# Window expansion by row phase, units loaded one pair sooner, and TensorE's order in the sampling steps

### What does this kernel compute?

```python
# x: (32, 16, 64, 64)
def _L0_conv_ref(x, ...):
    ...                                  # patch attention gives pf, window attention gives diag_scaled, nds, wv
    wfeat = _merge(jnp.einsum('...hnv,...hvd->...hnd', diag_scaled, pfh))
    wf = jnp.einsum('...hnv,...hvd->...hnd', nds, wv)
    wf = wf + _dwconv(wv, conv_w_w, conv_w_b, WN)
    wf = _merge(wf) @ Wout_w             # (32, 4, 1024) @ (1024, 16384)
    wfeat = wfeat + wf
    out = wfeat.reshape(b, WN, WN, WS, WS, C).transpose(0, 5, 1, 3, 2, 4).reshape(b, C, SZ, SZ)
    return out + x
def _L1_conv_ref(x, W_ref, b_ref, W_ws, b_ws):
    off = conv3x3(x, W_ref) + b_ref      # per channel 4 fields of (dy, dx)
    offs = [off, zeros, 2 - off]         # 9 places
    coords = offs + base
    samp = _grid_sample_zeros(x, coords[..., 0], coords[..., 1])     # bilinear, zero outside
    scr = samp.transpose(3, 4, 0, 1, 2).reshape(B, Hh, Ww, Cc, KE)
    out = jnp.einsum('bhwck,ck->bhwc', scr, W_ws) + b_ws
    return out.transpose(0, 3, 1, 2) + x
# L2, L3: conv3x3, relu, conv3x3, + x
```

### What was edited?

- The host lays out the window output weights in whole runs: one row of weights is contiguous in DRAM, 16 KB for each partition, where it was eight pieces of 2 KB a partition.
- The expansion goes through the rows by phase. Four rows of one phase make a tile of y with full 66-pixel lines; VectorE writes the four windows of a row with four operations of 32 partitions, where it wrote them with one of 128. A tile goes out in two stores in which each image and channel is one run of 1056 bytes, where four stores a row had pieces of 132 bytes. The patches' rows are loaded one row at a time in a ring of four, where they were loaded four rows at a time.
- The core's own images for sampling go to a DRAM tensor of their own, in phase order, one run for each image and phase; the load of a pair's image is four transfers, where it was one, and the constants are permuted to fit.
- A unit is loaded one pair before the pair that uses it, and units start at pair 18, where they started at 17. One more unit is left to the last stage.
- In a sampling step TensorE runs line, spread, fold, where it ran spread, line, fold.

```diff
@@ -824,9 +824,8 @@
                                  ).then_inc(slot_loaded[s], 16)
 
 
-            for row, t in enumerate(w_first):
-                sp.dma_start(t[:], w_out[:, row * ROW:(row + 1) * ROW].rearrange("(h p) n -> p h n", p=P)
-                             ).then_inc(w_first_loaded, 16)
+            for n, t in enumerate(w_first):
+                sp.dma_start(t[:].rearrange("p h n -> p (h n)"), w_out[n]).then_inc(w_first_loaded, 16)
             share_values(sp, 0)
 
...
+def rows_by_phase():
+
+    return [line - 1 for r in range(PHASES) for line in range(r or PHASES, WIN_SIDE + 1, PHASES)]
+
+
...
         w = [*w_first, *(sb(f"w{s}", [P, HEADS, ROW]) for s in range(2))]
         RING = len(w)
-        own = [sb(f"own{s}", [P, HEAD_ROWS * ROW]) for s in range(2)]
+        own = [sb(f"own{s}", [P, ROW]) for s in range(OWN_RING)]
         mixed = [sb(f"mixed{s}", [P, ROW]) for s in range(2)]
 
-        y = [sb(f"y{s}", [P, CH, WIN_SIDE + 2]) for s in range(2)]
+        y = [sb(f"y{s}", [WINS // 2 * BATCH, CH, LINES, PAD]) for s in range(2)]
         acc = [ctx.enter_context(nc.psum_tensor(f"exp_acc{s}", [P, ROW], F32)) for s in range(2)]
         w_loaded = [sem(f"w_loaded{s}") for s in range(RING)]
-        own_loaded = [sem(f"own_loaded{s}") for s in range(2)]
+        own_loaded = [sem(f"own_loaded{s}") for s in range(OWN_RING)]
...
         y_stored = [sem(f"y_stored{s}") for s in range(2)]
         acc_done, mixed_done, y_done, sides_zero = sem("acc_done"), sem("mixed_done"), sem("y_done"), sem("sides_zero")
-        ROWS = HEADS * HEAD_ROWS
-        STORED = 16 * WINS
+        STORED = 16 * 2
         windows = patches.rearrange("(b w x) d -> w b (x d)", b=BATCH, w=WINS)
         block = ctx.enter_context(nc.Block())
 
         @block.scalar
         def _(act):
-            for row in range(ROWS):
-                if row % HEAD_ROWS == 0:
-                    h = row // HEAD_ROWS
...
-                if row >= FIRST:
-
-                    since(act, acc_done, row + 1 - RING)
-                    act.dma_start(w[row % RING][:], w_out[:, row * ROW:(row + 1) * ROW].rearrange("(h p) n -> p h n", p=P)
-                                  ).then_inc(w_loaded[row % RING], 16)
+            def load_own(n):
+                row = ORDER[n]
+
+                since(act, mixed_done, n - OWN_RING + 1)
+                act.dma_start(own[n % OWN_RING][:], windows[:, :, row * ROW:(row + 1) * ROW]).then_inc(own_loaded[n % OWN_RING], 16)
+
+            for n in range(FIRST):
+                load_own(n)
+            for n in range(FIRST, ROWS):
+
+                since(act, acc_done, n - RING + 1)
+                act.dma_start(w[n % RING][:].rearrange("p h n -> p (h n)"), w_out[n]).then_inc(w_loaded[n % RING], 16)
+                load_own(n)
 
         @block.tensor
         def _(pe):
-            for row in range(ROWS):
-                s = row % 2
-                if row < FIRST:
+            for n in range(ROWS):
+                s, k = n % 2, n % RING
+                if n < FIRST:
                     pe.wait_ge(w_first_loaded, FIRST * 16)
                 else:
-                    k = row % RING
-                    pe.wait_ge(w_loaded[k], (row // RING + (k >= FIRST)) * 16)
-
-                since(pe, mixed_done, row - 1)
+                    pe.wait_ge(w_loaded[k], (n // RING + (k >= FIRST)) * 16)
+
+                since(pe, mixed_done, n - 1)
                 for h in range(HEADS):
...
 
         @block.vector
         def _(dve):
             for s in range(2):
-                dve.memset(y[s][:, :, 0:WIN_SIDE + 2:WIN_SIDE + 1], 0.0).then_inc(sides_zero, 1)
-            for row in range(ROWS):
-                s, h = row % 2, row // HEAD_ROWS
-                if row % HEAD_ROWS == 0:
-                    dve.wait_ge(own_loaded[h % 2], (h // 2 + 1) * 16)
-                dve.wait_ge(acc_done, row + 1)
-
-                since(dve, y_done, row - 1)
-                at = row % HEAD_ROWS * ROW
-                dve.scalar_tensor_tensor(mixed[s][:], own[h % 2][:, at:at + ROW], kept[:, h:h + 1], acc[s][:],
-                                         ALU.mult, ALU.add).then_inc(mixed_done, 1)
-
-                since(dve, y_stored[s], row // 2 * STORED)
-                dve.wait_ge(mixed_done, row + 1)
-                dve.tensor_tensor(y[s][:, :, 1:1 + WIN_SIDE].rearrange("p h c -> p c h"),
-                                  mixed[s][:].rearrange("p (c h) -> p c h", h=CH),
-                                  xw[:, row * ROW:(row + 1) * ROW].rearrange("p (c h) -> p c h", h=CH), ALU.add
-                                  ).then_inc(y_done, 1)
+                dve.memset(y[s][:, :, :, 0:PAD:PAD - 1], 0.0).then_inc(sides_zero, 1)
+            for n, row in enumerate(ORDER):
+                s, h, t, line = n % 2, row // HEAD_ROWS, n // LINES, n % LINES
+                dve.wait_ge(own_loaded[n % OWN_RING], (n // OWN_RING + 1) * 16)
+                dve.wait_ge(acc_done, n + 1)
+                dve.scalar_tensor_tensor(mixed[s][:], own[n % OWN_RING][:], kept[:, h:h + 1], acc[s][:], ALU.mult, ALU.add
+                                         ).then_inc(mixed_done, 1)
+                if line == 0:
+
+                    since(dve, y_stored[t % 2], t // 2 * STORED)
+                dve.wait_ge(mixed_done, n + 1)
+                for v in range(WINS):
+                    of, to, col = slice(v * BATCH, (v + 1) * BATCH), v // 2 * BATCH, 1 + v % 2 * WIN_SIDE
+                    last = dve.tensor_tensor(y[t % 2][to:to + BATCH, :, line, col:col + WIN_SIDE].rearrange("p h c -> p c h"),
+                                             mixed[s][of].rearrange("p (c h) -> p c h", h=CH),
+                                             xw[of, row * ROW:(row + 1) * ROW].rearrange("p (c h) -> p c h", h=CH), ALU.add)
+                last.then_inc(y_done, 1)
 
         @block.sync
         def _(sp):
             sp.wait_ge(sides_zero, 2)
-            for row in range(ROWS):
-                s = row % 2
-                sp.wait_ge(y_done, row + 1)
-                for v in range(WINS):
-                    right = v % 2
-                    col, line = right * (WIN_SIDE + 1), row + 1 + v // 2 * WIN_SIDE
-                    sp.dma_start(attended[:, line % PHASES, :, line // PHASES, col:col + WIN_SIDE + 1],
-                                 y[s][v * BATCH:(v + 1) * BATCH, :, right:right + WIN_SIDE + 1]).then_inc(y_stored[s], 16)
+            for t in range(TILES):
+                first = ORDER[t * LINES] + 1
+                sp.wait_ge(y_done, (t + 1) * LINES)
+                for v in range(2):
+                    at = (first + v * WIN_SIDE) // PHASES
+                    sp.dma_start(attended[:, first % PHASES, :, at:at + LINES, :].rearrange("b c g w -> b c (g w)"),
+                                 y[t % 2][v * BATCH:(v + 1) * BATCH].rearrange("p c g w -> p c (g w)")).then_inc(y_stored[t % 2], 16)
             for s in range(2):
-                sp.wait_ge(y_stored[s], ROWS // 2 * STORED)
+                sp.wait_ge(y_stored[s], TILES // 2 * STORED)
 
 
...
-                    sp.wait_ge(own_stored, PHASES * 16)
+                    sp.wait_ge(own_stored, 2 * PHASES * 16)
                     sp.wait_ge(stored[0], STORES)
                     sp.wait_ge(shared[0], SHARED)
-                    for to, src in ready.of_pair(0, own, coords):
+                    for to, src in ready.of_pair(0, own_images, coords):
                         sp.dma_start(to, src).then_inc(ready_loaded, 16)
                         loads += 1
...
-    return OWN_CH * per_channel - (per_channel + 1)
+    return OWN_CH * per_channel - (per_channel + 2)
 
...
-
-        return [(self.image[q % 2][:], own[q * PAIR:(q + 1) * PAIR, 1:1 + SIDE, 1:1 + SIDE])]
+    def image_of(self, q, own_images):
+
+        loads = []
+        for i in range(PAIR):
+            n, at = q * PAIR + i, i * SIDE
+            whole = (PHASES - 1) * (SIDE // PHASES)
+            loads.append((self.image[q % 2][at:at + whole, :], own_images[n, 1:PHASES, 0:SIDE // PHASES, 1:1 + SIDE]))
+            loads.append((self.image[q % 2][at + whole:at + SIDE, :], own_images[n, 0, 1:1 + SIDE // PHASES, 1:1 + SIDE]))
+        return loads
 
     def coords_of(self, q, t, at):
...
-                    since(sp, y_done, unit - 1)
+                coming = unit_of(q + 1)
+                if after and coming is not None:
+
+                    since(sp, y_done, coming - 1)
                     samples_written(IN_C)
-                    load_unit(unit, 1 - slot)
+                    load_unit(coming, 1 - slot)
                 if after:
 
                     since(sp, line_done, q * STEPS)
-                    load(ready.image_of(q + 1, own), image_loaded[1 - slot])
+                    load(ready.image_of(q + 1, own_images), image_loaded[1 - slot])
 
                     since(sp, spread_done, (q - 1) * STEPS + EDGE_AT + 1)
                     load(ready.edges_of(q + 1, at), edges_loaded[1 - slot])
...
```

(69 more changed lines are left out.)

15 lines of the change are left out of this document (10 added, 5 removed).

### What did one profiled run look like?

The page is one execution under the profiler, slowest core; times in us unless marked ns, Lnnn a source line. Parts: engine busy times, 40 slices in busy tenths (PEclk is TensorE's granted clock), DMA queues, the critical chain, the costliest instruction groups (busy, mean ns, idle before and its releaser), DMA issues. The chain is left out here.

```text
span 3404.5 us, 40665 instructions; the slowest of 8 cores (3368.0 to 3404.5 us)
## 1 busy us (share of the span) xinstructions
PE 2604.0 (76%) x15312; PEld 1196.8 (35%) x15312; DVE 1491.2 (44%) x2472; ACT 953.2 (28%) x1864; POOL 814.7 (24%) x839
## 2 busy tenths in 40 slices
PE   3799999969899945344444342999999989898979
PEld 2688888857644412111111110221222212121212
DVE  8265565546210010000001432666767766666652
ACT  6222221221223200000000121554545544444420
POOL 3111111110000000000000311554545545454532
PEclk9999999979999977666777766999999999999989
DMA  3011101135398878777889798565767666666631
GB/s 100 26 44 41 35 32 35 59 113 181 94 286 287 289 166 164 120 113 126 130 140 54 138 151 198 117 146 130 155 134 156 151 143 132 141 140 145 146 91 52
DMA packets 284282, 434.11 MB, mean 128 GB/s; under 512 B 112324, under 2 KB 195800, under 8 KB 263864
## 3 DMA queue, kind: packets, MB, share of 16 engines
q10 hardware_dynamic: 64768, 213.08, 31.3%
q1 hardware_dynamic: 212152, 196.17, 24.8%
q0 software_dynamic: 7168, 22.26, 2.0%
HBM read 371.45 MB, written 55.79 MB: 125 GB/s over the span
## 5 line engine op out<-in xcount | busy, mean ns | idle before, releaser
L1948 DVE SCALAR_TENSOR_TENSOR smp_picked<-ready_picks,ready_column,smp_line 128x512 f32<-128x512 bf16 x1024 | 706.5, 743 | 337.4 <-PE smp_line L1836 317.6
L1897 ACT ACTIVATE smp_away<-smp_t 128x512 int32<-128x512 f32 x1024 | 556.1, 595 | 540.9 <-PE smp_t L1797 485.9
L2016 POOL TENSOR_SCALAR smp_near<-smp_away 128x1024 f32<-128x1024 int32 (+1 forms) x544 | 546.5, 1008 | 465.9 <-ACT smp_away L1897 429.9
L1836 PE MATMUL smp_line<-smp_near,smp_columns 64*64 64x512 f32 x4096 | 574.9, 633 | 81.2 <-POOL smp_near L2016 64.2
L294 PE MATMUL att_proj<-feats_coarse,att_w_coarse 128*128 128x512 f32 x768 | 306.3, 399 | 19.0 <-POOL att_w_fine L480 19.0
L296 PE MATMUL att_proj<-feats_fine,att_w_coarse 128*128 128x512 f32 x768 | 300.4, 391 | 0.0
L295 PE MATMUL att_proj<-feats_coarse,att_w_fine 128*128 128x512 f32 x768 | 299.9, 391 | 0.0
L1063 PE MATMUL exp_acc<-window_w,window_mix 128*128 128x512 f32 x256 | 147.7, 743 | 194.1 <-DVE exp_mixed L1078 177.5
L1846 PE MATMUL smp_value_ps<-smp_picked,ready_fold 128*32 128x512 f32 x2048 | 277.9, 615 | 1.0 <-DVE smp_picked L1948 1.0
L1083 DVE TENSOR_TENSOR exp_y<-exp_mixed,window_pixels 128x512 f32<-128x512 f32 x32 | 35.4, 1107 | 550.3 <-DMA attended<-exp_y 550.1
L1063 PE MATMUL exp_acc<-exp_w,window_mix 128*128 128x512 f32 x256 | 136.8, 695 | 150.4 <-DVE exp_mixed L1078 129.2
(11 more groups left out here) (218 smaller groups left out, 2701.4 us busy)
## 6 DMA issues: line engine op xcount, KB each, us to landing
ready_picks<-planes ACTq DMA_DIRECT2D x248, 512.0 KB, 8.2
win_slots<-in_Wv_w_dram SPq DMA_DIRECT2D x64, 1024.0 KB
exp_w<-in_Wout_w_dram ACTq DMA_DIRECT2D x16, 2048.0 KB
window_w<-in_Wout_w_dram ACTq DMA_DIRECT2D x14, 2048.0 KB
planes<-off_out ACTq DMA_DIRECT2D x16, 640.0 KB, 10.6
attended<-exp_y SPq DMA_DIRECT2D x128, 66.0 KB, 18.0
off_x_in<-attended SPq DMA_DIRECT2D x8, 1056.0 KB
ln_x<-in_tokens_dram SPq DMA_DIRECT2D x16, 512.0 KB
```

The lines of the kernel that those rows point to most:

```text
L1836: last = pe.matmul(lines[i][half * SIDE:(half + 1) * SIDE, :], columns[slot][d, :], by[d, half, :], start=True, stop=True)
L1897: act.activation(to[:, half, :], t[:], ACT.Abs, scale=ONE).then_inc(away_done, 1)
L1948: dve.scalar_tensor_tensor(picked[(PAIR * tile + i) % (2 * GROUP)][:].rearrange("p (r x) -> p r x", r=PHASES), picks[m // LOADED][:, i, m ...
L2016: pool.tensor_scalar(to, by, -1.0 / ONE, 1.0, ALU.mult, ALU.add).then_inc(near_done, 1)
```

### How fast was the old version?

| | us |
|---|---|
| time, median of 3 runs (lowest, highest) | 3415.37 (3407.78, 3418.31) |
| time of the profiled execution | 3406.28 |
| its span, slowest core (fastest core) | 3404.5 (3368.0) |
| TensorE busy | 2604.0 (76%) |
| VectorE busy | 1491.2 (44%) |
| ScalarE busy | 953.2 (28%) |
| GpSimd busy | 814.7 (24%) |

### Faster or slower?

Change in run time: -12.5%.

The kernel after is faster: its time is 0.875 of the time before (95% interval 0.8674 to 0.8827), with 2976.79 us in the profiled execution. In two of its four runs (median of the four 3082.88 us), in some runs of most experiments, and on cores 0 to 3 in every run of the experiment with the own images, the cores of one die had a lower granted clock and took some per cent longer; the ratios are taken without such runs. The ratio stands for about 0.875 x 3416.8 = 2990 us. The prediction was 3010 us, between 2950 and 3070.

The account below looks back on a forecast made before the run. Small-piece stores were taken to bound the expansion, and late unit loads to delay sampling. From 3415 us, 345 for the expansion, 55 for sampling and 5 for the offset stage left 3010 us, 8 in 10 between 2950 and 3070.

Parts of the forecast that it names:

- The stores bound the expansion, by small pieces and not by bytes.: Expansion: VectorE waits 550.1 us for stores while DMA moves only 135 and 111 GB/s, so small pieces set the pace.
- The expansion falls from 630 to 285 us.: Expansion: with eight times longer pieces and waits every four rows it takes 285 us instead of 630, 345 less.
- The bounds set side by side: Expansion: 77 MB take 304 us, or 249 at full busy share; TensorE 226.7 or 268 us; VectorE 160 us.
- VectorE's share: Expansion: four operations a row add 106 us to 54, so 160 us, below the DMA and TensorE bounds.
- the 268 us given for TensorE at the clock of 0.70: Expansion: TensorE's matmuls counted like the value product's, 226.7 us, or 268 us at the clock of 0.70.
- One pair sooner the load is there, which gives 15 x 4 = 60 us.: Sampling: late unit loads make line matmuls wait behind GpSimd, 4 us a unit; loading one pair sooner saves 60 us.
- the term of 55: Sampling: 60 us from earlier unit loads, less about 5 for the unit that moves to the last stage.
- 5 us in the offset stage: Offset stage: own images as whole runs may save about 5 us.
- The new order has little to win, and might cost 0.7 us a step.: Sampling: order counted 0; if line waits 0.7 us in 576 steps, 403 us return, near 3420 us; slower: chance 0.02.

Follow-up runs that it names:

- two kernels beside it on the chip: Kernel after with TensorE's old order spread, line, fold (2998.49 us), and kernel after with the unit loaded in the pair that uses it (2992.03 us).

### Why was the prediction right in its sum and wrong in one of its reasons?

**The main cause of the measured 0.875 is the length of the pieces in which the expansion's result goes to DRAM.** With the 132-byte pieces put back alone, in 128 stores and with everything else of the change kept, the kernel took 3298.15 us (ratio 0.9569) and the expansion 625.0 us; with the full change the expansion takes 322.4 us, before it took 655.1 (means of 8 cores). With 128 stores of long pieces it takes 380.2 us: of the 303 us that come back, 245 are the length of the pieces at the same number of stores, and 58 the smaller, narrower stores.

- *The stores bound the expansion, by small pieces and not by bytes.* Right. VectorE waited 550 us for stores while DMA moved 111 to 135 GB/s at a busy share of 0.79 to 0.87. Short pieces put back filled the DMA engines to 0.96; long pieces in as many stores left them at 0.65. The wait every second row was not the cause: with a wait every fourth row and short pieces the time came back. The Trainium skill, "DMA: Bandwidth & Descriptors", Specifications, wants at least 512 bytes in a transfer for the full rate and says that below this the engine reads, modifies and writes. By that rule, the trace agrees in its direction: 132-byte pieces are below, 1056-byte pieces above, and for the same 8.7 MB the stores' queue held 46.8% of 625 us against 11.0% of 324 us.
- *Weights in whole runs.* The prediction gave them no part, and they have a small one: put back to 2 KB pieces alone, the kernel took 3019.7 us and the expansion 346.8, against 325 and 331 us in two kernels beside it on the chip, and the expansion began some 5 us later, which is most of the 6.6 us that were not forecast ahead of it. On the kernel before, as the only change, they gave a ratio of 0.9885. That the weights' queue took 61.7% of the DMA engines before was no sign of their cost: with whole runs alone, it took 48.9% and the stores' queue rose from 21.5 to 39.5%.
- *The expansion falls from 630 to 285 us.* The gain was near, 333 where 345 was forecast; the stage as measured (655 to 322 us) is longer than the stretch forecast, since the last stores' landing belongs to it. The bounds set side by side were the right ones: the stretch moved its 80 MB at 247 GB/s, near the 253 of the stage ahead, TensorE was busy 248 us of 324 and waited 58 us for weights, and VectorE's share was 160.8 us where 160 was forecast. The 285 us asked for more than the 253 GB/s of the stage ahead, which the stretch did not reach, so this term was too hopeful by some 12 us in its gain. One reading was off without harm: the 268 us given for TensorE at the clock of 0.70 are the busy time of 480 of the 512 matmuls; all of them take 268 x 512 / 480 = 286 us.
- *The step that failed: "One pair sooner the load is there, which gives 15 x 4 = 60 us."* The sampling did get shorter by 61.7 us, and 3.0 came back in the last stage, so the term of 55 was met in size, but by luck: the reason given covers at most a third of it. With the load of a unit put back to its own pair alone, the sampling lost 6 to 7 of the 62 us; with the old order of TensorE alone, 3 at most. With neither, but with the own images stored by phase, it took 1117.5 us on cores 4 to 7, and 1092.5 with all of the change; of these 25 us some 5 are the one unit that moves to the last stage, so earlier load and new order are worth some 20 together, and either is enough for most of it. The prediction read the wait for a unit as a price of its own, and it was not: on core 5 GpSimd waited 103.8 us for units before, 79.7 with the own images alone, and 38.9 with the late load but everything else new, where a unit landed 3.3 to 5.6 us after its issue (medians of cores 4 to 7) and not 7.2 to 7.6.
- *The step that was left out: the own images in the sampling.* The prediction gave them 5 us in the offset stage. Stored by phase and loaded in four transfers, alone on the kernel before, they took the sampling from 1153.1 to 1117.5 us (cores 4 to 7): pairs without any unit went from 33.7 to 32.6 us, and on core 5 the waits of 14.0 and 11.5 us for picks and coordinates in some 16 such pairs went away, though neither of these transfers was touched. The trace shows that the neighbours' transfers land sooner (the picks of core 5 in 7.8 us, median, where it was 8.3), not why. With all of the change such a pair takes 32.8 us, and VectorE waits for picks again (14.4 us on core 5 in the whole sampling), so these waits are not the whole account. The Trainium skill, "DMA: Bandwidth & Descriptors", in the section on why a DMA increments its semaphore by 16, spreads a copy over the largest number of engines up to 16 that divides the slowest dimension of both sides; the old load's was 2 (two images), and the new loads' are 3 and 16. The trace fits two engines for the old load, whose 128 packets of 256 bytes were never over four under way at once in the 154 loads that can be told apart; that this is what held up its neighbours no run here shows, so it stays a guess.
- *The new order has little to win, and might cost 0.7 us a step.* Right that it costs nothing: with it, no line matmul waits for GpSimd, so three steps of lead still cover the chain from spread to line.
- *The offset stage.* 5 us forecast, 24.3 measured (239.3 to 215.0). TensorE's wait there for the images read back fell from 139.8 us (core 1) to 104.2 us (core 2). With short stores in the expansion the stage stayed at 218.3, so their end is not what held it; the own images alone gave 214 to 243 us on four cores. Its cause stays open.
- *The sum.* 2990 us against 3010 is part luck: the expansion gave 12 us less than forecast, the offset stage 19 and the start 7 more.

### What carries over to other kernels?

Before counting bytes, divide them by the number of pieces: a store whose runs in DRAM are 132 bytes can hold the DMA engines as long as weights eight times its size, and it is shortened by collecting rows in SBUF until a run is longer (here 1056 bytes, the only longer one that was tried), even if VectorE then needs four operations for one. Keep such stores few and wide as well: cut into pieces of four images they were under way twice as long. And a wait found in a trace is not the gain of removing it: undo each part alone and in the complement, because two parts can hide the same wait, and a third can shorten it from the side.

### What was not expected of the hardware?

- The time of a DMA packet depends on what is beside it. The 65,536 short packets held 21.5% of the engines beside weights in 2 KB pieces, 39.5 to 46.8% beside weights in 16 KB runs, at about the same length of the stage; a sum of engine times from the traces of before and after forecast 3200 us for whole-run weights alone, a ratio of 0.94, and it was 0.9885.
- 128 stores of four images, 66 KB each in long pieces, cost 58 us more than 16 stores of 528 KB, at a DMA share of only 0.65, less than the 0.81 of after. Of their packets, no more than six were ever under way at once, four or fewer for 95% of the time; with stores of 32 images it was up to 17.
- TensorE's granted clock followed the density of its work: 0.69 and 0.70 in expansions where it waits for the stores, 0.82 with 380 us, 0.91 with 324 us, for the same 512 matmuls.
